# First attention of a two-layer adaLN block: the f16 split between ScalarE and VectorE, constant biases, and a reordered batch

### What is the reference?

```python
h = layernorm(x) * (1 + ca) + sa                 # adaLN, per sequence
xn = layernorm(h) * gamma + beta
q, k, v = heads(xn @ w_q), heads(xn @ w_k), heads(h @ w_v)
q, k = q / norm(q), k / norm(k)
resonance = 0.5 + 0.5 * tanh((q @ k.T - 0.27) * 15.0)
gate_q = 0.25 + 0.75 * sigmoid(q . g_q)
gate_k = 0.25 + 0.75 * sigmoid(k . g_k)
x = x + ga * ((resonance * gate_q[:, None] * gate_k[None, :]) @ v @ w_o + b_o)
```

### What does the change do?

The high part moves from DVE to ACT, behind the last tanh of the step. The low part and the doubling of the keys move from the end of DVE's step to the next step, behind `stats_1`; POOL doubles the queries in the next step too, between `norm_1` and `modulate`. On DVE `norm_1b` moves behind `square_sums` and the first Newton step. The three biases become numbers in the instructions in place of columns of an SBUF tile. The gate of the queries is left as a bare tanh, broadcast as it is written, and its scale and bias are applied in the copy of the transposed gates.

```diff
-    tanh_bias, gate_k_bias, gate_q_bias = (biases[:, i:i + 1] for i in range(3))
+    tanh_bias, gate_k_bias, gate_q_bias = -COLLAPSE * SHARPNESS, 0.625, 0.3125
...
                 def gate(n, p):
+                    by_kind = gate_in[:, :].rearrange("p (t k v) -> p t k v", t=TT, k=2)
                     act.wait_ge(gate_in_done, n + 1)
-                    wait(act, gates_done, n)
-                    nc.scalar.activation(gate_tanh[:, :, :, :].rearrange("p k t v -> p t k v"),
-                                         gate_in[:, :].rearrange("p (t k v) -> p t k v", t=TT, k=2),
-                                         ACT.Tanh, scale=0.5 / SPLIT_SCALE).then_inc(gate_tanh_done, 1)
-
+                    nc.scalar.activation(tanh_k[:, :].rearrange("p (t v) -> p t v", t=TT), by_kind[:, :, 1, :],
+                                         ACT.Tanh, scale=0.5 / SPLIT_SCALE).then_inc(tanh_k_done, 1)
                     wait(act, gates_psum, n - 1)
+                    nc.scalar.activation(tanh_q[p][:, :, :].rearrange("p t (v d) -> p t v d", d=HD),
+                                         by_kind[:, :, 0, :].unsqueeze(3).broadcast_to([P, TT, H, HD]), ACT.Tanh, scale=0.5 / SPLIT_SCALE)
+                    act.wait_ge(tanh_k_done, n + 1)
                     wait(act, values_done, n)
-                    act.wait_ge(gate_tanh_done, n + 1)
-                    nc.scalar.activation(gate_k[:, :], gate_tanh[:, 1, :, :].rearrange("p t v -> p (t v)"), ACT.Identity,
-                                         bias=gate_k_bias, scale=0.375)
-                    nc.scalar.activation(gate_q[p][:, :, :].rearrange("p t (v d) -> p (t v) d", d=HD),
-                                         gate_tanh[:, 0, :, :].rearrange("p t v -> p (t v)").unsqueeze(2).broadcast_to([P, TT * H, HD]),
-                                         ACT.Identity, bias=gate_q_bias, scale=0.1875).then_inc(gates_done, 1)
+                    nc.scalar.activation(gate_k[:, :], tanh_k[:, :], ACT.Identity, bias=gate_k_bias, scale=0.375).then_inc(gates_done, 1)
 
                 def gT_out(n):
                     act.wait_ge(gates_psum, n + 1)
                     wait(act, oT_done, n)
-                    nc.scalar.copy(gT[:, :], PG).then_inc(gT_done, 1)
+                    nc.scalar.activation(gT[:, :], PG, ACT.Identity, bias=gate_q_bias, scale=0.1875).then_inc(gT_done, 1)
+
+                def split_high(n, p):
+
+                    act.wait_ge(qkn_done, n + 1)
+
+                    wait(act, kstack_psum, n - 1)
+                    wait(act, qstack_psum, n - 1)
+
+                    nc.scalar.copy(part(p, 0), normed()).then_inc(hi_done, 1)
...
                         if c == 5 and there(b):
                             gT_out(b)
+                        if c == CHUNKS - 1 and there(b + 2):
+                            split_high(b + 2, p)
...
                     if fresh:
                         norm_1(pool, b + 3)
+                    if there(b + 1):
+                        double_queries(b + 1, 1 - p)
+                    if fresh:
                         modulate(pool, b + 3, 1 - p)
...
-                    if there(b + 2):
-                        double_queries(b + 2, p)
-
...
                     if ahead:
                         stats_1(dve, b + 3)
+                    if new:
+                        split_low(b + 1, 1 - p)
+                        double_keys(b + 1, 1 - p)
                     if older:
                         residual(b - 2)
...
                     if next_:
                         logits_out(b + 2)
-                    if ahead:
-                        norm_1b(dve, b + 3)
                     if next_:
                         square_sums(b + 2)
                     newton_of(1)
+                    if ahead:
+                        norm_1b(dve, b + 3)
                     if new:
                         keys_out(b + 1, 1 - p)
...
-                    if next_:
-                        split_high(b + 2, p)
-                        split_low(b + 2, p)
-                        double_keys(b + 2, p)
```

More of the change, by code:

```diff
@@ L312, in attention_0 @@
     wqk, wv, wo, gammacol, betacol, gqk = (sbuf[k] for k in ("wqk0", "wv0", "wo0", "gamma", "beta", "gqk"))
-    minus_half, eps, biases = sbuf["minus_half"], sbuf["eps"], sbuf["biases"]
-    tanh_bias, gate_k_bias, gate_q_bias = (biases[:, i:i + 1] for i in range(3))
+    minus_half, eps = sbuf["minus_half"], sbuf["eps"]
+    tanh_bias, gate_k_bias, gate_q_bias = -COLLAPSE * SHARPNESS, 0.625, 0.3125
     mod_norm = [sb(f"mod_norm{i}", [P, 2, D]) for i in range(2)]
@@ L328, in attention_0 @@
     nw = [sb(f"newton{i}", [P, 64]) for i in range(6)]
-    logits, gate_in, gate_tanh = sb("logits", [P, 64]), sb("gate_in", [P, 64]), sb("gate_tanh", [P, 2, TT, H])
-    gate_k, gate_q = sb("gate_k", [P, TT * H]), [sb(f"gate_q{i}", [P, TT, D]) for i in range(2)]
+    logits, gate_in, gate_k = sb("logits", [P, 64]), sb("gate_in", [P, 64]), sb("gate_k", [P, TT * H])
+    tanh_k = sb("tanh_k", [P, TT * H])
+    tanh_q = [sb(f"tanh_q{i}", [P, TT, D]) for i in range(2)]
     stack = [sb(f"stack{i}", [P, 2, TT * H, 4, HD], F16) for i in range(2)]
@@ L350, in attention_0 @@
     squares_done, norm2_done, newton, qkn_done, logits_done = map(sem, ("squares", "norm2", "newton", "qkn", "logits"))
-    gate_in_done, gate_tanh_done, gates_done, values_done = map(sem, ("gate_in", "gate_tanh", "gates", "values"))
+    gate_in_done, tanh_k_done, gates_done, values_done = map(sem, ("gate_in", "tanh_k", "gates", "values"))
     hi_done, lo_done, key_stacked, query_stacked, qT_done, kT_done = map(
@@ L579, in turn_gates @@
                     for t in range(TT):
-                        last = nc.tensor.transpose(PG[:, t * P:(t + 1) * P], gate_q[p][:, t, :], ident[:, :])
+                        last = nc.tensor.transpose(PG[:, t * P:(t + 1) * P], tanh_q[p][:, t, :], ident[:, :])
                     last.then_inc(gates_psum, 1)
@@ L725, in step @@
                 def step(b, p):
-                    fresh = there(b + 3) and not (isinstance(b, int) and b == -3)
+                    fresh = there(b + 3) and b != -3
                     if fresh:
                         norm_1(pool, b + 3)
+                    if there(b + 1):
+                        double_queries(b + 1, 1 - p)
+                    if fresh:
                         modulate(pool, b + 3, 1 - p)
@@ L794, in scale @@
                                             ALU.mult).then_inc(qkn_done, 1)
[L796 to L803, removed]
                 def split_low(n, p):
@@ L822, in gate_sums @@
                     dve.wait_ge(logits_done, n + 1)
-                    wait(dve, gate_tanh_done, n)
+                    wait(dve, gates_done, n)
                     def by_value(ap):
@@ L3042, in adaln_program @@
             "modcol": sb("modcol", [P, 5, B]), "minus_half": sb("minus_half", [P, 8]),
-            "eps": sb("eps", [P, 8]), "biases": sb("biases", [P, 3]),
+            "eps": sb("eps", [P, 8]),
             "small_scores": sb("small_scores", [1, 1], I32), "exact_weights": sb("exact_weights", [1, 1], I32),
@@ L3062, in adaln_program @@
         dram["fills"] = [(sbuf["minus_half"][:, :], -0.5), (sbuf["eps"][:, :], LN_EPS)]
-        dram["fills"] += [(sbuf["biases"][:, i:i + 1], v) for i, v in enumerate((-COLLAPSE * SHARPNESS, 0.625, 0.3125))]
         dram["experts_loaded"], dram["ffn_loaded"] = ctx.enter_context(nc.semaphore("experts_loaded")), ctx.enter_context(nc.semaphore("ffn_loaded"))
```

### What does the profiler show before the change?

The page is one execution under the profiler, slowest core; times in us unless marked ns, Lnnn a source line. Parts: engine busy times, 40 slices in busy tenths (PEclk is TensorE's granted clock), DMA queues, the critical chain, the costliest instruction groups (busy, mean ns, idle before and its releaser), DMA issues.

```text
span 1296.5 us, 36994 instructions
## 1 busy us (share of the span) xinstructions
PE 1207.8 (93%) x13717; PEld 808.7 (62%) x13717; DVE 1046.9 (81%) x2935; ACT 929.8 (72%) x1338; POOL 573.2 (44%) x793
## 2 busy tenths in 40 slices
PE   3899999999997899996999999999789999999998
PEld 2555555555544667774555555555368888888876
DVE  5899999999967787757899999999556777777763
ACT  0699999999993565542788888888657676776775
POOL 2455555555522243323343334334146565565653
PEclk7799999999999999998999999999979999999999
DMA  5411111111102122102000000000000000000000
GB/s 136 151 35 36 38 38 37 38 38 38 30 10 58 47 57 59 44 19 82 31 15 15 18 14 15 18 15 14 7 1 10 9 17 9 17 17 10 17 9 27
DMA packets 48061, 41.91 MB, mean 32 GB/s; under 512 B 5377, under 2 KB 46689, under 8 KB 47361
## 3 DMA queue, kind: packets, MB, share of 16 engines
q1 hardware_dynamic: 47872, 39.45, 10.7%
HBM read 35.09 MB, written 4.34 MB: 30 GB/s over the span
## 4 chain that ended last, share of the span: by engine, by line
PE 48%; DVE 3%; issue 1%; ACT 0%; POOL 0%; DVEq 0%; POOLq 0%
PE psum_all L2821 24%; PE psum_all L2356 9%; PE psum_all L2342 4%; PE psum_all L2123 2%; PE psum_all L2382 2%; PE psum_all L2319 1%; PE psum_all L2328 1%; PE psum_all L2368 1%; PE psum_all L2309 1%; PE psum_all L2868 1%; PE psum_all L2374 1%; PE psum_all L2115 0%; PE psum_all L2683 0%; DVE ffn_gated L2977 0%; DVE ffn_xhat L2674 0%
## 5 line engine op out<-in xcount | busy, mean ns | idle before, releaser
L2443 ACT ACTIVATE a_probs<-psum_all 128x1024 f32<-128x1024 f32 x256 | 248.2, 1023 | 68.0 <-PE psum_all L2342 67.9
L2821 PE MATMUL psum_all<-ffn_hi,weights_r 128*128 128x512 f32 x704 | 283.5, 403 | 8.9 <-issue 3.6
L688 ACT ACTIVATE probs<-psum_all,biases 128x1024 f32<-128x1024 f32 x256 | 270.4, 1114 | 25.5 <-PE psum_all L594 25.5
L2821 PE MATMUL psum_all<-ffn_lo,weights_r 128*128 128x512 f32 x704 | 278.2, 395 | 0.0
L2785 POOL TENSOR_TENSOR ffn_lo<-ffn_full,ffn_hi 128x512 fp32r<-128x512 f32 x143 | 185.0, 1302 | 132.2 <-ACT ffn_hi L2898 99.2
L2821 PEld LDWEIGHTS psum_all<-ffn_hi,weights_r 128*128 128x128 f32 x704 | 134.4, 191 | 45.8 <-DVE ffn_full L2982 8.9
L2821 PEld LDWEIGHTS psum_all<-ffn_lo,weights_r 128*128 128x128 f32 x704 | 134.6, 191 | 26.2
L607 PE MATMUL psum_all<-probs,vpad 128*32 128x257 f32 x2048 | 138.0, 387 | 0.3 <-ACT probs L688 0.3
L2356 PE MATMUL psum_all<-a_probs,vpad 128*32 128x256 f32 x2048 | 137.6, 386 | 0.6 <-DVE a_sums L2521 0.6
L2910 ACT ACTIVATE ffn_full<-psum_all,scales 128x512 f32<-128x512 f32 x128 | 88.2, 689 | 68.6 <-PE psum_all L2821 68.5
L2785 DVE TENSOR_TENSOR ffn_lo<-ffn_full,ffn_hi 128x512 fp32r<-128x512 f32 x64 | 54.6, 853 | 79.7 <-ACT ffn_hi L2913 79.7
(11 more groups left out here) (232 smaller groups left out, 2641.2 us busy)
## 6 DMA issues: line engine op xcount, KB each, us to landing
a_mod_gate<-modulation_table SPq DMA_DIRECT2D x64, 128.0 KB, 2.9
X<-in_x SPq DMA_DIRECT2D x32, 128.0 KB, 3.2
a_mod_norm<-modulation_table SPq DMA_DIRECT2D x32, 128.0 KB, 3.0
f<-in_f SPq DMA_DIRECT2D x2, 2048.0 KB, 10.3
e_mod_norm<-modulation_table SPq DMA_DIRECT2D x32, 128.0 KB, 3.1
out<-X SPq DMA_DIRECT2D x16, 256.0 KB, 2.3
e_gates<-modulation_table SPq DMA_DIRECT2D x32, 64.0 KB, 2.8
weights<-in_h SPq DMA_DIRECT2D x2, 1024.0 KB, 7.8
```

The costliest lines, as they stand in the source:

```text
L688: nc.scalar.activation(probs[:, c % 4, :, :, 0:T].rearrange("p r k q -> p (r k) q"), SC[c % 2].rearrange("p (a q) -> p a q", q=T), ACT.Tan ...
L2443: nc.scalar.activation(probs[:, c % 4, :, :, :].rearrange("p r k q -> p (r k q)"), SC[c % 2], ACT.Exp, scale=float(np.float32(1.0) / np.sq ...
L2821: ins = nc.tensor.matmul(dst, weights[:, w0:w0 + P], part[layer][:, k, :], start=first and i == 0, stop=last and i == len(parts) - 1)
```

### How fast was the old version?

| what | value |
|---|---|
| median time of 3 runs (lowest to highest) | 1300.12 us (1297.47 to 1300.64) |
| time of the profiled execution, and its span | 1298.31 us, 1296.5 us |
| busy share of the span: PE, DVE, ACT, POOL | 93%, 81%, 72%, 44% |
| busy in 200 to 250 us (first attention): PE, DVE, ACT, POOL | 48.55, 47.10, 45.96, 26.88 us |
| granted PE clock in that stretch | 1.00 |
| DVE high-part cast (L803), mean | 418 ns |
| DVE low part (L807) and doubling of the keys (L812), mean | 692 and 294 ns |
| POOL doubling of the queries (L718), mean | 1146 ns |
| first Newton step (L761) and copy of the logits (L817) on DVE, in one batch | 0.23 and 0.21 us |
| ACT gate tanh, gate_k, gate_q (L666, L673, L675), mean | 246, 321, 492 ns |
| wait of the first tanh of a batch for its scores (ACT L688 for PE L594), 60 to 360 us | 15.8 us over 27 times |

### What was expected?

The prediction took the loop through DVE and POOL to bound the first attention's batch: 0.41 us more over some 29 full batches is 12 us, less 2 us at filling and draining, 1300 + 12 - 2 = 1310 us, 8 times in 10 between 1283 and 1318.

### Faster or slower?

The kernel now needs 0.63% more time.

The changed kernel took 1309.26 us (median of 5 runs, 1308.01 to 1310.94), against 1300.64 us for the kernel before on the same chip (1297.47 to 1303.82). The ratio is 1.0063, 95% interval 1.0041 to 1.0085: slower, by 8.6 us in the medians. The span of the profiled execution went from 1296.5 to 1306.1 us.

A forecast was written before the change was run, and what follows sets the result against it.

The forecast's parts named there:

- The batch grows by 0.41 us: First attention, loop through DVE and POOL: 0.90 - 0.39 - 0.10 = 0.41 us more, to 11.27 us a batch.
- The late `norm_1b` costs 0.90 us in place of a wait of 0.39 us: On DVE, `norm_1b` behind square sums (0.68 us) and a Newton step (0.23 us): about 0.90 us replaces the 0.39 us rstd wait.
- The cast taken from VectorE gives back only 0.10 us: On DVE, removing the 0.42 us cast ahead of the values was allowed 0.10 us, as values hardly start before PE's matmuls end.
- Filling and draining gain 2 us: Where the pipeline fills and drains, ACT's shorter tanh tiles, gates and copy were to save about 2 us.
- The sum of 10 us over the kernel before: Whole program: 12 us lost over some 29 full batches, 2 us gained at the ends, 1300 to 1310 us.
- ScalarE's gain pays nothing in a batch: ACT in the first attention: its work gets shorter, but it waits for PE already, 15.8 us in 27 batches.
- The strongest way to the other side, that ScalarE holds the batch: Rival: ACT holds the batch, shorter tanh tiles and DVE's lighter order give about 0.5 us a batch, 1285 us; chance of faster 0.28.

### Why was the prediction right, and where it was off?

The main cause of the loss is the place of `norm_1b` in VectorE's order. In the changed kernel it stands behind the square sums and the first Newton step, so GpSimd gets `xhat` later, writes `h` later, and VectorE, which has too little to do meanwhile, waits 0.81 us for `h` in every batch. Moving `norm_1b` alone in the kernel before, with all else untouched, took 1313.04 us against 1299.05 us, a ratio of 1.0094 (1.0073 to 1.0114), and lengthened a batch from 10.886 to 11.295 us.

- **The batch grows by 0.41 us: the size held, its terms less so.** Measured were 0.39 us, from 10.886 to 11.275 us.
- **The late `norm_1b` costs 0.90 us in place of a wait of 0.39 us, so 0.51 us: right in kind, a little too large.** Moved alone in the kernel before it cost 0.41 us. The square sums and the Newton step ahead of it take less than 0.90 us from start to start: 0.86 us in the kernel before (256.10 to 256.96 us), and 0.82 us with the move alone, where the Newton step takes 195 ns in place of 230. With these, 0.82 - 0.39 = 0.43 us.
- **The cast taken from VectorE gives back only 0.10 us, since the values can't start before the matmuls end: right in kind, too small if all of the gain is the cast's.** VectorE did wait there, 0.24 us a batch. With GpSimd's doubling of the queries put ahead of `norm_1` a batch of the changed kernel took 11.082 us, 0.21 us less than the kernel before with the late `norm_1b`. So the rest of the change (the cast, the later low part and doubling of the keys, the constant biases, the gate) is worth about 0.21 us; no run shows the cast's part by itself.
- **The new place of GpSimd's doubling was not in the sum: this step was missing.** It runs beside VectorE's first Newton step there, which takes 393 ns in place of 230. Putting the doubling ahead of `norm_1`, its place before the change, shortened the batch by 0.19 us. So the three parts are 0.41 - 0.21 + 0.19 = 0.39 us. They are differences between neighbouring kernels, so they must add up, and their sizes depend on each other: with `norm_1b` early the new place of the doubling costs 0.42 us (11.055 against 10.638 us). The forecast for a batch came out near partly by luck, as its two sizes that were off, by 0.10 and 0.11 us, nearly cancel the 0.19 us that it left out.
- **Filling and draining gain 2 us: wrong, they cost 1.8 us.** GpSimd writes `h` 32 times, and the batches have their full length from the fifth writing on: 27 of them, not 29, took 10.2 us longer together. The fifth writing came 3.0 us later (63.83 for 60.83 us), and the stretch from the last writing to the last pair of tanh tiles was 1.2 us shorter, so the two ends cost 1.8 us. The first tanh tile starts 3.4 us later (44.72 for 41.28 us). The cast for the next sequence stands ahead of it in ScalarE's order and starts only at 44.20 us, while the scores of the first two tiles were done at 43.17 us (42.55 + 0.62). With the late `norm_1b` alone the first tanh tile started at 43.05 us, so that much of the delay is there without the cast.
- **The sum of 10 us over the kernel before: near the 8.6 us measured, partly by luck.** At the last pair of tanh tiles the changed kernel was 11.98 us behind, and at the end of the profiled execution 9.6 us. The 2.4 us between them lie in the part that the change leaves alone, and within its scatter: it took 907.2 to 911.6 us in eight traces.
- **ScalarE's gain pays nothing in a batch: right.** With the three biases in SBUF columns again a tanh tile took 1110 ns in place of 1020, and the batch 11.259 us in place of 11.275. Of what the prediction had as shorter, the tanh tiles and the gates were, while the copy of the transposed gates was not: 383 ns for 374.
- **The strongest way to the other side, that ScalarE holds the batch: no.** With the bias columns the eight tanh tiles of a batch took 0.72 us longer in sum, and the batch did not grow. The high part back on VectorE made it worse, 1325.25 us.

Where the change's own gain went is settled by two more runs. Putting `norm_1b` back alone gave 1302.35 us, still slower than before (1.0027, 1.0011 to 1.0044), as `norm_1b` then ran beside the doubling and its halves took 651 ns. Putting it back and the doubling ahead of `norm_1` as well gave 1289.28 us, 0.9932 (0.9915 to 0.9949) of the kernel before, and 10.638 us a batch in place of 10.886. So the rest of the change, the moved cast among it, was worth 0.25 us a batch there; two choices of order hid it.

### What carries over to other kernels?

An instruction that feeds a chain through another engine and back belongs as early in its engine's order as its inputs allow; a wait ahead of it is not idle time to be filled if the filling delays the chain by more than the wait. When work is moved between engines, look also at what will run beside it on VectorE and GpSimd, since an order that is good by itself can be spoiled by its neighbour. A wait that goes away in the profile says nothing until the place is found where the next one comes up.

### What did the runs show of the hardware?

VectorE's and GpSimd's instructions are not independent in time. A half of `norm_1b`, a tensor_scalar of 128x128 f32, took 344 ns away from GpSimd's doubling (a tensor_tensor of 128x512 f16), and 651 ns in the mean of two halves when they were issued just behind its start; the pair ended 0.34 us after the doubling. A tensor_scalar of 128x64 took up to 727 ns in the mean beside it, and 195 to 230 ns away from it. A tensor_reduce of 128x512 started together with the doubling and took 0.67 us, as long as in the kernel before (0.68 us). The page "SBUF — State Buffer" of the Trainium skill says, under "Who interferes with whom", that copy, cast and tensor_scalar can use the ports that VectorE shares with GpSimd, that whoever starts first holds them for its whole instruction, and that tensor_reduce never contends on trn2. The traces agree in kind: the 0.34 us are about one half of `norm_1b`, and the reduce kept its 0.67 us. They show less than a whole instruction lost, though. The 128x64 step ended 0.04 us behind the doubling, sooner than the 0.20 us that it takes alone; and a doubling issued 0.04 us behind a VectorE copy of 0.29 us, as in the kernel before, took 1.15 us in place of 1.04, so it lost 0.10 us where the copy had 0.25 us still to run.

A bias in an SBUF column costs ScalarE 93 ns in a 128x1024 tanh (1113 against 1020 ns) and 98 ns in the 128x256 copy of the gates (481 against 383 ns). The page "ScalarE: Activation LUTs" of the Trainium skill puts a pointer operand at about 93 ns, under "What ACT_TABLE_LOAD costs". The rows agree.
